# Weighted products of two key heads in one stretch, with seven transposed-probability buffers and six of values

## The edit

The first two batches are computed as before. From the third batch on (`b >= ALONE`) the weighted products of a unit are held back until those of the next one are due; then both units are done in one stretch, each into its half of the same PSUM bank, and VectorE copies the whole bank at once. The transposed probabilities get seven buffers in rotation in place of four, the values six in place of four, and the load of a unit's queries and keys waits for the scores that used the slot last, with a wait of its own for the values.

```diff
+V_SLOTS = 6
+T_SLOTS = 7
+ALONE = 2
...
-        probT = sb("probT", [P, 4, BANK])
+        probT = [sb(f"probT_{i}", [P, BANK]) for i in range(4)]
...
+        probT += [sb(f"probT_{i}", [P, BANK]) for i in range(4, T_SLOTS)]
+        vv += [sb(f"vv_{i}", [P, 2, HD]) for i in range(SLOTS, V_SLOTS)]
...
+        def probT_slot(u):
+            n = u - SUB * ALONE
+            return u % 4 if n < 0 else n % T_SLOTS
+
         def probT_used(b, k):
-            return 2 * (KVH * b + k // 3) - (2 if k % 3 == 0 else 1)
+            u = SUB * b + k
+            for old in range(u - 1, -1, -1):
+                if probT_slot(old) == probT_slot(u):
+                    return 2 * (old // 3) + (1 if old % 3 < 2 else 2)
+            return 0
+
+        def v_slot(n):
+            return n % SLOTS if n < KVH * ALONE else (n - KVH * ALONE) % V_SLOTS
+
+        def v_used(n):
+            for old in range(n - 1, -1, -1):
+                if v_slot(old) == v_slot(n):
+                    return 2 * (old + 1)
+            return 0
...
                 if free:
-                    sp.wait_ge(pv_done, 2 * (KVH * b + unit - SLOTS + 1))
+                    sp.wait_ge(s_done, 3 * (KVH * b + unit - SLOTS + 1))
+                    wait(sp, pv_done, v_used(KVH * b + unit))
...
             def weighted(b, k):
-                unit = k // 3
-                if k % 3 < 2:
+                units = (k // 3,) if b < ALONE else (k // 3 - 1, k // 3)
+                if k % 3 < 2 or b >= ALONE and k % 6 < 5:
                     return
-                for i in range(3):
-                    taken(b, k - 2 + i)
+                for i in range(3 * units[0], k + 1):
+                    taken(b, i)
...
-                wait(pe, att_ready, KVH * b + unit)
+                wait(pe, att_ready, KVH * b + units[0])
+                for j, unit in enumerate(units):
+                    u0 = SUB * b + 3 * unit
+                    v, o = vv[v_slot(KVH * b + unit)], OBANK[:, j * SEQ:(j + 1) * SEQ]
+                    for t in range(2):
+                        for h in range(REP):
+                            src = probT[probT_slot(u0 + h // 2)][:, (2 * t + h % 2) * P:(2 * t + h % 2 + 1) * P]
+                            mm = nc.tensor.matmul(o[HD * h:HD * (h + 1), P:2 * P], v[:, t, :], src,
+                                                  start=t == 0, stop=t == 1, skip_group_check=True)
+                    mm.then_inc(pv_done, 1)
...
+                    for h in range(REP):
+                        mm = nc.tensor.matmul(o[HD * h:HD * (h + 1), 0:P], v[:, 0, :],
+                                              probT[probT_slot(u0 + 2)][:, h * P:(h + 1) * P], start=True, stop=True,
+                                              skip_group_check=True)
+                    mm.then_inc(pv_done, 1)
...
             def out_unit(b, k, behind):
                 unit = k // 3
-                if k % 3 == 2:
+                if k % 3 == 2 and b < ALONE:
...
+                if k % 6 == 5 and b >= ALONE:
+                    dve.wait_ge(pv_done, 2 * (KVH * b + unit + 1))
+                    if behind:
+                        dve.wait_ge(att_lo_ready, 4 * (b - 1) + unit // 2 + 1)
+                    nc.vector.tensor_copy(att[:, unit - 1:unit + 1, :].rearrange("p k s -> p (k s)"),
+                                          OBANK[:, :]).then_inc(att_ready, 2)
```

More of the change, by code:

```diff
@@ L521, in load_unit @@
                       .then_inc(unit_ld[slot], 16)
-                sp.dma_start(vv[slot][:, :, :], v_scr[s, HD * unit:HD * (unit + 1)].rearrange("(t p) c -> p t c", p=P))\
+                sp.dma_start(vv[v_slot(KVH * b + unit)][:, :, :], v_scr[s, HD * unit:HD * (unit + 1)].rearrange("(t p) c -> p t c", p=P))\
                   .then_inc(unit_ld[slot], 16)
@@ L916, in weighted @@
             def weighted(b, k):
-                unit = k // 3
-                if k % 3 < 2:
+                units = (k // 3,) if b < ALONE else (k // 3 - 1, k // 3)
+                if k % 3 < 2 or b >= ALONE and k % 6 < 5:
                     return
-                for i in range(3):
-                    taken(b, k - 2 + i)
-                v = vv[unit % SLOTS]
-                if isinstance(b, int) and b == 0 and unit == 0:
+                for i in range(3 * units[0], k + 1):
+                    taken(b, i)
@@ L926, in weighted @@
+                if b == 0 and k == 2:
                     pe.wait_ge(f_copied, 2 * EARLY)
-                wait(pe, att_ready, KVH * b + unit)
-                for t in range(2):
-                    for h in range(REP):
-                        src = probT[:, (k - 2 + h // 2) % 4, (2 * t + h % 2) * P:(2 * t + h % 2 + 1) * P]
-                        mm = nc.tensor.matmul(OBANK[HD * h:HD * (h + 1), P:2 * P], v[:, t, :], src,
-                                              start=t == 0, stop=t == 1, skip_group_check=True)
@@ L1339, in probs_out @@
                 wait(act, pv_done, probT_used(b, k))
-                copy(probT[:, k % 4, :], TBANK[k % 2][:, :]).then_inc(pT_act, 1)
+                copy(probT[probT_slot(u)][:, :], TBANK[k % 2][:, :]).then_inc(pT_act, 1)
             def att_high(b, pair):
@@ L1768, in probs_out @@
                     wait(dve, pv_done, probT_used(b, k))
-                    nc.vector.tensor_copy(probT[:, k % 4, :], TBANK[k % 2][:, :]).then_inc(pT_dve, 1)
+                    nc.vector.tensor_copy(probT[probT_slot(u)][:, :], TBANK[k % 2][:, :]).then_inc(pT_dve, 1)
             def out_unit(b, k, behind):
                 unit = k // 3
-                if k % 3 == 2:
+                if k % 3 == 2 and b < ALONE:
                     dve.wait_ge(pv_done, 2 * (KVH * b + unit + 1))
```

## The computation

```python
xq, xk = _apply_rope(xq), _apply_rope(xk)
keys = jnp.repeat(xk, 4, axis=1)
values = jnp.repeat(xv, 4, axis=1)
scores = jnp.einsum('bhsd,bhtd->bhst', xq, keys) / sqrt(32)
probs = softmax(where(causal, scores, -inf))
out = jnp.einsum('bhst,bhtd->bhsd', probs, values)
x = layernorm(x + out @ w_o)
x = layernorm(x + cross_attention(x, ctx))
x = layernorm(x + ffn(x))
```

## Baseline

| What | Value |
|---|---|
| Time, median of 3 | 1259.14 us (1256.8 to 1260.54) |
| Profiled execution, its own time | 1260.72 us |
| Span in the profile | 1257.9 us |
| TensorE busy (PE) | 1232.7 us, 98% |
| Weight loads busy (PEld) | 1041.5 us, 83% |
| VectorE busy (DVE) | 862.9 us, 69% |
| ScalarE busy (ACT) | 580.6 us, 46% |
| GpSimd busy (POOL) | 615.5 us, 49% |
| Share of the chain that ended last | PE 88%, DVE 6%, POOL 2% |

### Profiler output for the unedited kernel

How to read it: one execution, slowest core, us unless ns; L and a number is a source line. 1 busy time by engine, 2 the same in 40 slices (tenths; PEclk the granted TensorE clock), 3 DMA queues, 4 the chain that set the end, 5 groups by cost and what they waited for, 6 DMA issues and landing times.

```text
span 1257.9 us, 23612 instructions
## 1 busy us (share of the span) xinstructions
PE 1232.7 (98%) x8134; PEld 1041.5 (83%) x8134; DVE 862.9 (69%) x2510; ACT 580.6 (46%) x1659; POOL 615.5 (49%) x520
## 2 busy tenths in 40 slices
PE   8999999999999999999999999999999999899997
PEld 6888889998778888888877787888888888788886
DVE  7999989565877888788776973344363625866564
ACT  5131213556777777877760121342342524632322
POOL 3512112458666776776750000454556454975552
PEclk9999999998999999999999999999999999999999
DMA  8154436363864444435433112427243354633221
GB/s 287 70 201 146 148 117 204 118 202 125 223 186 140 119 137 139 130 119 149 129 120 128 38 50 101 151 68 252 79 156 116 132 204 151 217 134 117 86 83 67
DMA packets 130870, 174.12 MB, mean 138 GB/s; under 512 B 36672, under 2 KB 91968, under 8 KB 130112
## 3 DMA queue, kind: packets, MB, share of 16 engines
q1 hardware_dynamic: 130752, 172.62, 42.0%
HBM read 115.94 MB, written 56.62 MB: 137 GB/s over the span
## 4 chain that ended last, share of the span: by engine, by line
PE 88%; DVE 6%; POOL 2%; ACT 1%; DMA 1%; issue 1%; SPq 1%; POOLq 0%; DVEq 0%; ACTq 0%
PE bank L966 14%; PE bank L775 12%; PE bank L777 12%; PE bank L776 12%; PE bank L903 6%; PE bank L888 5%; PE bank L861 5%; PE bank L1206 4%; PE bank L1208 4%; PE bank L1207 4%; PE bank L931 3%; PE bank L826 2%; PE bank L784 1%; PE bank L935 1%; DVE bits L1674 1%
## 5 line engine op out<-in xcount | busy, mean ns | idle before, releaser
L2176 POOL TENSOR_TENSOR prob<-prob,rinv 128x512 f32<-128x512 f32 x192 | 206.8, 1078 | 149.1 <-DVE rinv L1761 149.0
L1328 ACT ACTIVATE prob<-bank,nmax 128x256 f32<-128x256 f32 (+1 forms) x512 | 211.6, 430 | 77.8 <-DVE nmax L1753 76.9
L1753 DVE CUSTOM_DVE_ANT_0 bank<-bank,mask 128x256 f32<-128x256 f32 (+1 forms) x512 | 170.3, 385 | 36.3 <-issue 26.8
L903 PE MATMUL bank<-ident,prob 128*128 128x128 f32 x768 | 115.9, 274 | 2.3 <-POOL prob L2176 1.5
L903 PEld LDWEIGHTS bank<-ident,prob 128*128 128x128 f32 x768 | 94.9, 141 | 26.5 <-POOL prob L2176 3.3
L1328 ACT ACTIVATION_READ_ACCUMULATOR prob<-bank,nmax 128x1 f32 x512 | 109.8, 214 | 0.0
L1908 DVE SCALAR_TENSOR_TENSOR k_lo<-bank,bA,k_hi 128x512 fp32r<-128x512 f32 x32 | 24.0, 751 | 122.1 <-ACT k_hi L1461 120.7
L966 PE MATMUL bank<-wo_hi,att_hi 128*128 128x512 f32 x256 | 104.4, 408 | 2.5 <-issue 2.5
L888 PE MATMUL bank<-k,q 96*128 96x256 f32 (+1 forms) x512 | 104.3, 306 | 1.0 <-DMA vv<-v_scr 0.9
L966 PE MATMUL bank<-wo_hi,att_lo 128*128 128x512 f32 x256 | 101.6, 397 | 0.0
L966 PE MATMUL bank<-wo_lo,att_hi 128*128 128x512 f32 x256 | 101.6, 397 | 0.0
(11 more groups left out here) (221 smaller groups left out, 3252.4 us busy)
## 6 DMA issues: line engine op xcount, KB each, us to landing
q<-qk_scr SPq DMA_DIRECT2D x192, 128.0 KB, 2.5
x_st<-x_scr SPq DMA_DIRECT2D x32, 512.0 KB, 4.5
qk_scr<-rot SPq DMA_DIRECT2D x60, 256.0 KB, 2.7
xc_in<-x_cols SPq DMA_DIRECT2D x32, 256.0 KB, 4.7
y<-x SPq DMA_DIRECT2D x16, 512.0 KB, 3.6
x_scr<-y SPq DMA_DIRECT2D x16, 512.0 KB, 3.4
cx_in<-ctx_in SPq DMA_DIRECT2D x16, 512.0 KB, 4.8
x_scr<-x_st SPq DMA_DIRECT2D x16, 512.0 KB, 2.9
```

What stands on the lines that cost most here:

```text
L903: mm = nc.tensor.transpose(tb[:, at * P:(at + 1) * P], prob[:, k % 4, c:c + P], ident[:, :])
L1328: mm = nc.scalar.activation(prob[:, k % 4, i * keys:(i + 1) * keys], SBANK[pos][:, i * keys:(i + 1) * keys], ACT.Exp, bias=nmax[:, k % 4, ...
L1753: mm = nc.vector.tensor_tensor_reduce(part, part, mask[:, 2 * P - keys:2 * P], 1.0, BIGGEST, ALU.add, ALU.min, nmax[:, k % 4, i:i + 1])
L2176: nc.gpsimd.tensor_tensor(pr, pr, rinv[:, k % 4, 0:n].unsqueeze(2).to_broadcast([P, n, keys]), ALU.mult)\
```

## Measured

The edit hardly moved the run time (-0.32%).

The changed kernel took 1254.88 us (median of 18 runs, 1252.96 to 1258.19) against 1259.11 us before (18 runs, 1256.8 to 1261.78). The ratio is 0.9968, 95% interval 0.9961 to 0.9974: faster by 4.0 us, between 3.3 and 4.9. The single profiled executions differ by more, 1257.9 and 1252.2 us of span, and stand for one run each.

A forecast was written before the change was run, and what follows sets the result against it. TensorE was taken to bound the attention stage: 24 entries and exits at 0.28 us save 6.7 us, less about 0.5 for the drain, leaving about 6 us, or 1253.0 us. The range was 1249.5 to 1257.0.

The forecast's parts named there:

- TensorE sets the time of the stage: Attention stage: TensorE busy for all 40 us from 545, so time leaves only if its own sequence gets shorter.
- Going into a stretch and out of it costs 0.28 us, 24 of them 6.7: TensorE around weighted products: entry 0.18 us, exit 0.10; six batches with four pairs each drop 24 of both, 6.7 us.
- All of it lies on the path, and only 0.5 us is given back, at the end of the stage: Attention stage: the whole 6.7 us shortens the kernel, less about 0.5 us for the drain at the stage's end.
- The seventh buffer, the values' buffers and the earlier loads do not bind: Load and buffer waits: should not bind, as queries and keys may come earlier and the seventh buffer lets copies run ahead.
- The drain, the work behind the last scores, costs about 0.5 us: End of the attention stage: about 0.5 us given back, as the last unit's output comes with a wider copy.
- The way to a slower kernel, that ScalarE falls behind where three steps have no stretch: Three steps without a stretch: ScalarE late, TensorE waits 0.5 us per pair, 5 us lost, 1264 us; chance of slower 0.05.
- The range to 1257.0: Whole kernel: the high end of the forecast time, 1257.0 us, has only a part of the entries saved.

## Looking back

### Why the prediction was right in the time, and what it missed

The main cause of the 4.0 us is that TensorE, which was busy throughout the middle of the attention stage, goes into a stretch of weighted products and out of it 24 times fewer than before. Two units (a unit is one key head with its four query heads) took 11.67 us in the changed kernel against 12.00 before, 0.33 us less, and 24 pairs make 7.9 us. About 3.75 us of that came back as a new wait at the starts of five batches.

1. **TensorE sets the time of the stage: right.** From 380 to 640 us TensorE was busy for all 260 us in the kernel before. After the change it was busy for 257.88, and VectorE for 212.92, ScalarE for 206.85 and GpSimd for 185.88.
2. **Going into a stretch and out of it costs 0.28 us, 24 of them 6.7: right in kind, too small in size.** Dropping one of each saved 0.33 us, 7.9 in all. The rows read for the prediction are the 0.18 us of the way in and the 0.10 of the way out; it left out that the sixteen records of the second unit take 0.43 us and not 0.46, and that scores behind a stretch take 0.50 us and others 0.48. The kernel before with 48 stretches cut in two, so with 48 more of both and the same arithmetic, was 14.9 us slower (12.0 to 17.6), and its unit took 6.30 us in place of 6.01. The Trainium skill says in TensorEngine Tiling (Array Packing), section Tiling Modes, that a change of the tiling mode, and not only of the tile, drains TensorE. The trace agrees, though no run here shows a drain as such: passing from the 128x128 transposes to products of 128x32 cost 0.18 us more than passing on to the scores, leaving them cost about 0.11 more than staying, and between two units of the same form there was no such cost.
3. **All of it lies on the path, and only 0.5 us is given back, at the end of the stage: this step failed.** The prediction looked at the waits for loads and for buffers, and at the end of the stage. It did not look at who used the time of a removed stretch for something else. At the start of a batch GpSimd computes the low part of the earlier attention output (the remainder behind its high part; the projection multiplies both), and the first projection matmul waits for it. Before, the low part was ready 0.39 us early, with a stretch worth 0.97 us on TensorE's way. Without that stretch it was 0.48 us late, the matmul started 0.10 us behind it, and a second wait cost 0.17. In five batches this is 5 x 0.75 = 3.75 us. With the two low parts computed one step earlier the changed kernel took 1250.29 us, 8.3 us below the kernel before (6.7 to 9.9), and these waits were gone from its trace. The same edit to the kernel before left its time as it was: ratio 1.0004 (0.9991 to 1.0016). It had no such wait at these five boundaries. At the first boundary of all, where both kernels wait about 2.55 us, the edit put two waits of 3.20 us together in its place.
4. **The seventh buffer, the values' buffers and the earlier loads do not bind: right.** TensorE waited for none of them from 380 us on. (Between 310 and 370 us, in the second batch and at the start of the third, the profiled execution shows 1.9 us of waits for loaded values against 0.9 before, and the other kernels tried show 0.3 to 3.2. Whether the change has a part in that stays open. The last scores of the second batch started at 354.78 us after the change and at 354.45 before.) They are also no gain: with all of them and a stretch for each unit the kernel took 1258.01 us, ratio 0.9996 (0.9987 to 1.0005).
5. **The drain, the work behind the last scores, costs about 0.5 us: too much.** In the last transposes and products TensorE waited 1.5 us for ScalarE's copies after the change, and 1.6 us before. The wider last copy showed at most as some 0.15 us around one projection matmul.
6. **The way to a slower kernel, that ScalarE falls behind where three steps have no stretch: it did not happen.** ScalarE was busy for 80% of the stage from 380 us on (206.85 of 260), and TensorE waited for it only in the drain.

The measured terms sum to 7.9 - 3.75 - 0.15 = 4.0 us, and the comparison of the runs has 4.0 (3.3 to 4.9). The prediction's terms were 6.7 - 0.5, about 6 us. It read the gain from the right rows, 1.2 us too small, and had no term for the 3.75 us of new waits. The range to 1257.0 left room for entries that are not saved; all were saved, and it was the new waits that used the room. That the time fell into the range owes something to luck.

### What to carry to other kernels

Where TensorE is never idle, look at the starts of groups of matmuls and compare the same group with two different successors; the difference is the price of changing the form, and work of the same form can be put together to save it. Before counting such a saving, go through every other engine's result that TensorE needs soon after the place that gets shorter, and take its margin from the trace: a result that is 0.39 us early will not cover a shortening of 0.97. The repair can then be a change to a schedule table, and the same repair in the old kernel shows whether it is a repair or a gain of its own. Its trace is worth reading even when its time has not moved: here one wait had gone at the first boundary and two others had come.

### What was not expected of the hardware

Two units' products in one stretch have no cost where they meet: the last eight records of the first took 0.22 us to the start of the second, against 0.33 us to the scores. One entry and one exit were worth 0.33 us where 24 of them were removed, and 0.29 where 48 were added.

The profile called the first boundary wait "issue", 0.42 us, although TensorE started 0.10 us after GpSimd's result and the wait went away when that result came earlier. The 2.55 us at the first boundary of all have the same name and the same pattern: GpSimd's low part ended at 308.38 us and the matmul started at 308.49. The group of the projection in the kernel after, from 380 to 640 us, TensorE's matmuls and weight loads together, had both names:

```profile
its engine sat idle before it (us, times) until:
  issue: 4.8, 10
  POOL att_lo L2216: 1.6, 5
```

Five boundaries, five waits that name GpSimd, and ten recorded as "issue", five of them for the matmul and five for its weight load. A wait under this name that comes back at the same place in every batch is worth a look at what other engines ended just ahead of it.
